# Attention sums that run backward over the columns, and a residual input that is streamed instead of gathered

## The chip, the cores and the metric

The kernel runs on one core of a Trainium2 chip. The metric is the device time of one execution in microseconds (us); the median of three runs counts. Engines: PE is TensorE (PEld its weight loads), DVE VectorE, ACT ScalarE, POOL GpSimd, and SP the sync engine, which here only issues DMAs. A queue is the in-order instruction stream of one engine.

## What is computed

Four graph layers on 50,000 nodes with 256 features; there are 50,000 edges, sorted by destination `dst`, so that the edges into one node are a contiguous run.

```python
x = layernorm(x + L0(x))   # two hops: msg = segment_sum(norm * h[src], dst), relu, h @ W.T + b
x = layernorm(x + L1(x))   # attention: alpha = a_src.h[src] + a_dst.h[dst] + sum(relu(edge_attr @ We) * h[dst])
                           # softmax over each dst run, out = segment_sum(h[src] * attn, dst)
x = layernorm(x + L2(x))   # attention: e = leaky_relu(eh[src] + ee + et[dst]), softmax, segment_sum
x = layernorm(x + L3(x))   # filt = silu(rbf @ Wf1) @ Wf2, msg = x[dst] * filt, agg = segment_sum(msg, src),
                           # two dense layers, batch norm over all nodes
```

## The kernel before

**Layout.** Edges lie in a grid of P = 128 partitions and C = 392 columns: a partition holds 392 consecutive edges. A node's row is kept in DRAM at the place of one edge of its run (nodes without edges take the places of the other edges of the runs). Flags per edge tell the place in a run: `isfirst`, `islast`, `same` (equal to the edge before it), `follows` (equal to the edge after it).

**Stages.** They run one after the other, each in a block of its own that ends with a wait of all engines: setup (degrees, index lists), `hop_edges(0)`, `hop_nodes` (second hop, W product, layernorm; writes X1 and the table T1), `attention_nodes(1)` (writes X2, T2, ET), `attention_nodes(2)` (writes X3), `filter_edges`, `update_nodes`, `finish_nodes`.

**The attention stages.** A tile is G = 4 columns, so there are N = 98 tiles. Before, both attentions go forward over the columns (`cols_of(t)` is columns 4t to 4t+3), while `hop_nodes` goes backward. A forward running sum is complete on the *last* edge of a run, so results of the attentions lie at last edges, and those of `hop_nodes` at first edges. Hence attention 1, which needs its input row x next to its result, gathers it through an index: `take` on POOL issues four indirect DMAs a tile through `turn_i` (L1357). Attention 2 reads x with one direct DMA a tile from SP (`load_nodes`, L1321), since its input already lies at last edges. POOL issues, for each tile of attention 1, in this order: four gathers of `rows` by source (L1345), four of `rowsd` by destination (L1351), four of `xt` for the tile before (L1357, `every([(gather, 0), (gather_owners, 0), (take, 1)])`). Each indirect DMA brings 128 rows, one to each partition.

Every engine has an order written out by hand, each entry being (stage, lag in tiles):

```python
PE   every([(tabulate, TABLE), (encode, ENC), (add_residual, NODE), (turn_x, SHIFT)])
DVE  every([(score, SCORE), (combine, NODE), (ln_shift, SHIFT), (invert_weights, NODE), (add, ADD), (cut_weights, NODE),
            (mix, NODE), (join, NODE), (ln_stats, NODE), (ln_measure, NODE)])
SP   every([(load_attr, 0), (clear, 0), (keep_sums, 3)])        # lags: ENC 0, SCORE 1, ADD 2, NODE 3, SHIFT 4, TABLE 5
```

On PE a tile is: `encode` (psE from attr, L1374; one bank, free again when DVE has made enc, L1523), `add_residual` (psRes from the bias and xt, L1382 and L1384; one bank), `turn_x` (psX in two halves, each copied to xT by ACT before the next, L1394 and L1444), `tabulate` (psV, L1402). On DVE it begins with enc (L1523), which waits for `rowsd` and for psE, and ends with ln_measure (L906); the join L1591 waits for psRes. Rings: four buffers of rows and sums (NR), three of xt, z, xo, attr and rowsd.

**Setup's end.** DVE makes index lists in a long chain (`link`: each instruction waits for the one before). When the last is made, SP writes `degs` into table XT (L726), and `hop_edges(0)` can begin; its first POOL instructions fetch `brow` (L776). In `hop_edges(0)` DVE makes further lists between tiles (`turns_of_rows`, L188 to L203).

Of the kernel before, what the change touches and what calls it, by code (L numbers as in the profile page):

```python
# [18 lines left out]
P = 128  # L19
D = 256  # L20
# [62 lines left out]
def build(nc, N, x, src, dst, dst_prev, dst_next, ew, rbfT, attr3T, attr64T, w0T, b0, w1T, w1, a1, encW, bias1,  # L83
# [46 lines left out]
    with ExitStack() as keep:  # L130
# [4 lines left out]
        index_i, input_i, turn_i = sb("index_i", [P, 3, C], I32), sb("input_i", [P, C], I32), sb("turn_i", [P, C], I32)  # L135
        isfirst, notfirst, islast, notlast, follows = [sb(n, [P, C]) for n in ("isfirst", "notfirst", "islast", "notlast", "follows")]
        fix_sum, fix_half, fix_i = sb("fix_sum", [P, 1]), sb("fix_half", [P, 1]), sb("fix_i", [P, 1], I32)
        tail_i, start_e = sb("tail_i", [P, 1], I32), sb("start_e", [P, 1], I32)
        fix_t, first_f = sb("fix_t", [P, 1], I32), sb("first_f", [P, 1])
# [3 lines left out]
        first_e, pcol, cols = sb("first_e", [P, 1], I32), sb("pcol", [P, 1]), sb("cols", [P, C])  # L143
# [3 lines left out]
        ident, before, earlier, chain, chainT, penT = [sb(n, [P, P]) for n in ("ident", "before", "earlier", "chain", "chainT", "penT")]  # L147
# [16 lines left out]
        rowid, dst_f, brow, carried_r = listing_sb("rowid", [P, C]), listing_sb("dst_f", [P, C]), listing_sb("brow", [P, 2, XW]), listing_sb("carried_r", [P, C])  # L164
# [23 lines left out]
        def turns_of_rows(e, link):  # L188
            link(e.tensor_copy(tail_i[:], brow[:, 1, D + 3:D + 4]))
            link(e.tensor_tensor(dst_f[:], rowid[:], isfirst[:], ALU.mult))  # L190
            link(e.tensor_copy(dst_f[:, 0:1], brow[:, 0, D + 2:D + 3]))
            link(e.tensor_tensor_scan(carried_r[:], same[:], dst_f[:], 0.0, ALU.mult, ALU.add))
            link(e.tensor_copy(dst_i[:], carried_r[:]))
            link(e.tensor_tensor(carried_r[:], carried_r[:], rowid[:], ALU.subtract))
            link(e.tensor_scalar(carried_r[:], carried_r[:], -1.0, None, ALU.add))
            link(e.tensor_tensor(carried_r[:], carried_r[:], islast[:], ALU.mult))
            link(e.tensor_tensor(carried_r[:], carried_r[:], rowid[:], ALU.add))
            link(e.tensor_scalar(carried_r[:], carried_r[:], 1.0, None, ALU.add))
            link(e.tensor_copy(turn_i[:], carried_r[:]))
            link(e.tensor_scalar(dst_f[:], rowid[:], first_f[:], None, ALU.is_equal))  # L200
            link(e.tensor_tensor(dst_f[:], dst_f[:], carried_r[:], ALU.mult))
            link(e.tensor_reduce(first_f[:], dst_f[:], AX, ALU.add))
            link(e.tensor_copy(fix_t[:], first_f[:]))  # L203

        def setup():
            with ExitStack() as ctx:
# [53 lines left out]
                firsts, lasts = tmp("firsts", [P, C]), tmp("lasts", [P, C])  # L260
# [59 lines left out]
                with nc.Block() as block:  # L320
# [34 lines left out]
                    def _(e):  # L355
# [19 lines left out]
                        link(e.tensor_scalar(notlast[:], islast[:], -1.0, 1.0, ALU.mult, ALU.add))  # L375
                        link(e.tensor_scalar(pen[:], same[:], -1.0, -NONE, ALU.add, ALU.mult))

                        e.memset(follows[:, C - 1:C], 0.0)
                        link(e.memset(penw[:], NONE))
                        for h in range(H):  # L380
                            by_head = penw[:, 0:C // QA * H * (QA + 1)].rearrange("p (t h g) -> p t h g", h=H, g=QA + 1)
                            link(e.tensor_copy(by_head[:, :, h, 1:QA + 1], pen[:].rearrange("p (t g) -> p t g", g=QA)))
                        link(e.memset(unit[:], 1.0))
                        link(e.tensor_scalar(number[:], cols[:], low[:], -OUT, ALU.add, ALU.add))
                        link(e.tensor_copy(follows[:, 0:C - 1], same[:, 1:C]))
# [9 lines left out]
                        link(e.tensor_scalar(penT[:], chainT[:], -1.0, -NONE, ALU.add, ALU.mult))  # L395
# [135 lines left out]
                with nc.Block() as block:  # L531

                    clamped, rooted, based, carried = sem("clamped"), sem("rooted"), sem("based"), sem("carried")
                    DEG, NUMBER, LEAD, ROW = 3, 8, 17, 26

                    @block.vector
                    def _(e):
# [26 lines left out]
                        link(e.tensor_scalar(lasts[:], number[:], base[:], -1.0, ALU.add, ALU.add))  # L564
                        link(e.tensor_tensor(lasts[:], lasts[:], has[:], ALU.mult))
# [55 lines left out]
                with nc.Block() as block:  # L621
# [5 lines left out]
                    ids, r1, r2 = tmp("ids", [P, C]), tmp("r1", [P, C]), tmp("r2", [P, C])  # L627
# [6 lines left out]
                    def _(e):  # L634
# [96 lines left out]
        def hop_edges(hop):  # L731
# [3 lines left out]
            with ExitStack() as ctx:  # L735
# [9 lines left out]
                with nc.Block() as block:  # L745
# [52 lines left out]
                    def _(e):  # L798
# [30 lines left out]
                        def list_rows(i, s):  # L829
# [5 lines left out]
                            elif rest == 7 and t == 11:  # L835
                                e.wait_ge(bounded, 32)
                                turns_of_rows(e, link)
# [1297 lines left out]
```

## Time and profile before

| | |
|---|---|
| median of three runs | 6938.64 us (6932.25 to 6943.95) |
| the profiled execution | 6938.97 us, span 6937.2 us |
| setup, hop_edges(0), hop_nodes | 0 to 590, 590 to 1125, 1125 to 2188 us |
| attention 1 | 2188.7 to 3736 us, 98 tiles, with its correction to 3770 |
| attention 2 | 3770 to 4780 us, 98 tiles |
| filter, update, finish | 4806 to 5612, 5612 to 6430, 6430 to 6937 us |
| busy over the whole span | PE 73%, DVE 79%, ACT 50%, POOL 58% |

Since the stages follow each other with a wait of all engines between them, a share over the whole span says little; each stage has to be read for itself. Times of a stage are measured from the start of the span.

### The profile page before, as it was taken

The numbers are of one execution on the slowest core, as the hardware profiler recorded it, in microseconds if no ns is written. First come the engines' busy times: TensorE is split into PE (matmuls) and PEld (weight loads), VectorE is DVE, ScalarE is ACT, GpSimd is POOL, SyncE is SP. The second block draws the span as 40 slices with busy tenths as digits, with TensorE's granted clock in tenths as the row PEclk, the third lists the DMA queues.
The fourth block names the chain that finished last, engine by engine and source line by source line (L and its number), as shares of the span: only waits on it lengthen the run. The fifth ranks groups of instructions, "written<-read, shape, count | busy, mean of one in ns | idle before, by whom it ended". The sixth has DMA issues, their size and how long they took to land. (4 is left out here: it accounts for less than half of the span.)

```text
span 6937.2 us, 82611 instructions
## 1 busy us (share of the span) xinstructions
PE 5075.5 (73%) x19558; PEld 3375.8 (49%) x19558; DVE 5495.8 (79%) x15789; ACT 3450.6 (50%) x9241; POOL 3993.9 (58%) x3957
## 2 busy tenths in 40 slices
PE   6940003999996887888886666666999989999444
PEld 3520002777774444444443222223777768888222
DVE  7996766888885787878785999997999966666676
ACT  3613675777774444444442222223555534444788
POOL 5924776777775777777773333332777720000677
PEclk9975556999997778887776555556999999999555
DMA  9958898999995777777774777774888877777899
GB/s 308 406 203 171 289 318 269 315 311 311 313 310 196 250 251 251 255 252 255 252 253 155 230 226 229 231 229 140 136 137 138 137 195 256 256 257 256 278 315 306
DMA packets 962802, 1707.82 MB, mean 246 GB/s; under 512 B 219641, under 2 KB 478445, under 8 KB 962195
## 3 DMA queue, kind: packets, MB, share of 16 engines
q1 hardware_dynamic: 538130, 905.31, 38.8%
q0 software_dynamic: 207808, 479.25, 28.3%
q10 hardware_dynamic: 216384, 317.98, 12.5%
q8 instruction: 166, 2.72, 0.2%
q14 instruction: 314, 2.56, 0.1%
HBM read 860.71 MB, written 892.73 MB: 253 GB/s over the span
## 5 line engine op out<-in xcount | busy, mean ns | idle before, releaser
L1345 POOL DMA_INDIRECT rows<-T,index_i x784 | 745.6, 951 | 712.0 <-DVE sums L1564 496.0
L933 ACT ACTIVATE xo<-z,shift,rsd 128x256 f32<-128x256 f32 x1568 | 828.8, 587 | 356.4 <-DVE shift L927 342.8
L2011 POOL DMA_INDIRECT xt<-X,node_i x392 | 370.8, 946 | 949.5 <-POOLq L2081 825.9
L1384 PE MATMUL psRes<-xt,ident 128*128 128x512 f32 x784 | 732.2, 1034 | 0.0
L1758 POOL DMA_INDIRECT A<-comb,ai x392 | 617.6, 1575 | 182.1 <-ACT comb L1820 119.9
L1402 PE MATMUL psV<-w2s,xT 128*128 128x272 f32 x1568 | 511.6, 485 | 124.6 <-ACT xT L1444 66.1
L899 DVE BATCH_NORM_STATS2 row_stats<-z 128x6 f32<-128x256 f32 x1568 | 570.5, 416 | 6.8
L1402 PEld LDWEIGHTS psV<-w2s,xT 128*128 128x128 f32 x1568 | 354.2, 236 | 267.5 <-ACT xT L1444 94.4
L1351 POOL DMA_INDIRECT rowsd<-T,dst_i x392 | 396.5, 1012 | 119.4 <-issue 118.8
L771 POOL DMA_INDIRECT rows<-XT,src_i x392 | 392.4, 1001 | 121.5 <-issue 108.5
L1012 POOL DMA_INDIRECT xt<-in_x,input_i x392 | 385.3, 983 | 119.5 <-issue 118.9
L912 ACT ACTIVATE sd<-mean_var,epsc 128x4 f32<-128x4 f32 x196 | 58.3, 297 | 794.7 <-DVE mean_var L906 794.7
L1006 POOL DMA_INDIRECT rows<-S,index_i x392 | 382.0, 974 | 122.6 <-issue 118.0
L1382 PE MATMUL psRes<-b3s,ones 3*128 3x512 bf16 x392 | 207.6, 530 | 329.9 <-DVE z L1591 329.9
L1357 POOL DMA_INDIRECT xt<-X,turn_i x392 | 371.1, 947 | 119.4 <-issue 118.8
L2023 PE MATMUL psN<-ident,ht 128*128 128x128 f32 x784 | 217.7, 433 | 283.5 <-ACT ht L2038 283.5
L876 PE MATMUL psC<-sums,chainT 128*128 128x256 f32 x2 | 1.2, 697 | 562.0 <-PEq L745 562.0
L1148 PE MATMUL psV<-w1s,xT 128*128 128x272 f32 x1568 | 396.5, 396 | 18.2 <-ACT tt L1100 17.7
L1134 PE MATMUL psZ<-w0s,rT 128*128 128x256 f32 x1568 | 395.5, 396 | 0.0
L1920 PE MATMUL psH<-aT,wu1s 128*128 128x256 f32 x1568 | 372.7, 381 | 0.0
L1787 PE MATMUL psF<-wf2s,hid 128*128 128x256 f32 x1568 | 372.4, 381 | 0.0
L1920 PE MATMUL psO<-hid,wu2s 128*128 128x256 f32 x1568 | 370.2, 379 | 0.0
(447 smaller groups left out, 13735.7 us busy)
## 6 DMA issues: line engine op xcount, KB each, us to landing
S<-sums SPq DMA_DIRECT2D x196, 544.0 KB, 4.3
A<-wide_zero SPq DMA_DIRECT2D x196, 512.0 KB
S<-sums SPq DMA_DIRECT2D x392, 256.0 KB, 3.8
X<-xo ACTq DMA_DIRECT2D x196, 512.0 KB, 4.1
T<-tt ACTq DMA_DIRECT2D x196, 280.0 KB, 4.7
T<-tt ACTq DMA_DIRECT2D x98, 544.0 KB, 3.8
XT<-in_x SPq DMA_DIRECT2D x1, 50176.0 KB
XE<-xe SPq DMA_DIRECT2D x196, 256.0 KB, 3.5
```

The source lines that it names most:

```text
L771: e.indirect_dma_start(rows[s][:, k, :], None, table, bass.IndirectOffsetOnAxis(ap=at_i[:, c:c + 1], axis=0))\
L899: ins = e.bn_stats(row_stats[s][:, k, :], z[s][:, k, :])
L933: ins = e.activation(y[s][:, k, :], z[s][:, k, :], ACT.Identity, bias=shift[s][:, k, :], scale=rsd[s][:, k, :])
L1012: e.indirect_dma_start(xt[t % NH][:, k, :], None, x.rearrange("p c d -> (p c) d"), bass.IndirectOffsetOnAxis(ap=input_i[:, column(t, k)], ...
L1134: mm = e.matmul(psZ[t % 2][:, k * D:(k + 1) * D], rT[t % NS][:, k, m * P:(m + 1) * P], w0s[:, m, :], start=False, stop=k == G - 1 and m == ...
L1148: mm = e.matmul(psV[k][:, 0:DW], xT[t % NS][:, k, m * P:(m + 1) * P], w1s[:, m, :], start=m == 0, stop=m == K - 1)
L1345: e.indirect_dma_start(rows[t % NR][:, k, :], None, table, bass.IndirectOffsetOnAxis(ap=at_i[:, column(t, k)], axis=0))\
L1351: e.indirect_dma_start(rowsd[t % NX][:, k, :], None, T1, bass.IndirectOffsetOnAxis(ap=dst_i[:, column(t, k)], axis=0))\
L1384: mm = e.matmul(psRes[:, at].rearrange("p (g d) -> p g d", g=2), ident[:], xt[t % NX][:, half * 2:half * 2 + 2, :], start=False, stop=True)
L1402: mm = e.matmul(psV[k % 2][:, 0:DW], xT[t % NT][:, k, m * P:(m + 1) * P], w2s[:, m, :], start=m == 0, stop=m == K - 1)
L1758: e.indirect_dma_start(A[q % len(A)], bass.IndirectOffsetOnAxis(ap=ai[s][:, k, :], axis=0), comb[s][:, k, :], None, compute_op=ALU.add).th ...
L1920: mm = e.matmul(ps[:, n, :], w[:, m, n * P:(n + 1) * P], a[s][:, m, :], start=m == 0, stop=m == K - 1)
```

## The change

Both attentions now go backward over the columns (`cols_of(t)` is columns C-4(t+1) on), with the scans, the running sum and the carried maximum turned round (`same` and `follows`, first and last of a tile change places). Results lie on a run's first edge in all stages. So attention 1's `take` is gone, and `load_nodes`, one direct DMA a tile on SP, stands in its place with lag 1. The lists for it (`turn_i`, `fix_t`, `first_e`, `lasts`, `tail_i`, `notlast`) are gone from setup and `hop_edges(0)`, as is one of three columns of `index_i`. `filter_edges` goes forward over the columns, as it now spreads a node's row from the first edge of a run to the later ones.

```diff
-        def turns_of_rows(e, link):
-            link(e.tensor_copy(tail_i[:], brow[:, 1, D + 3:D + 4]))
+        def owners_of_rows(e, link):
             link(e.tensor_tensor(dst_f[:], rowid[:], isfirst[:], ALU.mult))
-            link(e.tensor_copy(dst_f[:, 0:1], brow[:, 0, D + 2:D + 3]))
+            link(e.tensor_copy(dst_f[:, 0:1], brow[:, D + 2:D + 3]))
             link(e.tensor_tensor_scan(carried_r[:], same[:], dst_f[:], 0.0, ALU.mult, ALU.add))
             link(e.tensor_copy(dst_i[:], carried_r[:]))
-            link(e.tensor_tensor(carried_r[:], carried_r[:], rowid[:], ALU.subtract))
...
-            link(e.tensor_copy(fix_t[:], first_f[:]))
...
-                        link(e.tensor_scalar(notlast[:], islast[:], -1.0, 1.0, ALU.mult, ALU.add))
...
-                        link(e.tensor_tensor(at_first[:], in_first[:], islast[:], ALU.mult))
-                        link(e.tensor_tensor(near[:], number[:], at_first[:], ALU.mult))
-                        link(e.tensor_reduce(base[:], near[:], AX, ALU.add))
-                        link(e.tensor_scalar(first_e[:], base[:], OUT, None, ALU.add))
-                        link(e.tensor_scalar(first_f[:], base[:], OUT, None, ALU.add))
...
-                        link(e.tensor_scalar(lasts[:], number[:], base[:], -1.0, ALU.add, ALU.add))
-                        link(e.tensor_tensor(lasts[:], lasts[:], has[:], ALU.mult))
...
-                        link(e.tensor_tensor(r2[:], lasts[:], ids[:], ALU.add))
-                        link(e.tensor_tensor(r2[:], r2[:], empty[:], ALU.subtract))
-                        link(e.tensor_copy(node_i[:], r2[:]))
+                        link(e.tensor_copy(node_i[:], r1[:]))
                         link(e.tensor_copy(degs[:, :, 2], r1[:]))
-                        link(e.tensor_copy(degs[:, :, 3], r2[:]))
...
                         if not hop:
-                            for j, c in enumerate((0, C - 1)):
-                                e.indirect_dma_start(brow[:, j, :], None, XT, bass.IndirectOffsetOnAxis(ap=dst_i[:, c:c + 1], axis=0)).then_inc(bounded, 16)
+                            e.indirect_dma_start(brow[:], None, XT, bass.IndirectOffsetOnAxis(ap=dst_i[:, 0:1], axis=0)).then_inc(bounded, 16)
...
-                gathered, attred, taken = stage_of("gathered", NR, G), stage_of("attred", NX, 1), stage_of("taken", NX, G if layer == 1 else 1)
+                gathered, attred, taken = stage_of("gathered", NR, G), stage_of("attred", NX, 1), stage_of("taken", NX, 1)
...
                 def cols_of(t):
-                    return bass.ds(t * G, G)
+                    return bass.ds(C - (t + 1) * G, G)
...
                         if layer == 1:
-                            every([(load_attr, 0), (clear, 0), (keep_sums, 3)])
+                            every([(load_attr, 0), (load_nodes, 1), (clear, 0), (keep_sums, 3)])
...
-                        def take(t):
-                            hold(e, *ran(residual, t - NX))
-                            for k in range(G):
-                                e.indirect_dma_start(xt[t % NX][:, k, :], None, xin, bass.IndirectOffsetOnAxis(ap=turn_i[:, column(t, k)], axis=0))\
-                                    .then_inc(arrival(taken, t), 16)
-
                         if layer == 1:
-                            every([(gather, 0), (gather_owners, 0), (take, 1)])
+                            every([(gather, 0), (gather_owners, 0)])
...
-                                ins = e.tensor_tensor_scan(all_t[:, ::-1, h], follows[:, ::-1], own_t[:, ::-1, h], 0.0, ALU.mult, ALU.add)
+                                ins = e.tensor_tensor_scan(all_t[:, :, h], same[:], own_t[:, :, h], 0.0, ALU.mult, ALU.add)
...
-                            link(e.tensor_tensor_scan(flat(mx[s][:]), pw, flat(lg[s][:]), 0.0, ALU.add, ALU.max))
+                            link(e.tensor_tensor_scan(flat(mx[s][:])[:, ::-1], pw[:, ::-1], flat(lg[s][:])[:, ::-1], 0.0, ALU.add, ALU.max))
                             hold(e, *ran(maxed, t - NR))
-                            link(e.tensor_tensor_scan(flat(mb[s][:])[:, ::-1], nxt[:, ::-1], flat(mx[s][:])[:, ::-1], 0.0, ALU.add, ALU.max))
...
+                            link(e.tensor_tensor_scan(flat(mb[s][:]), nxt, flat(mx[s][:]), 0.0, ALU.add, ALU.max))
...
                         def take(i, s):
-                            c = bass.ds(C - (i * NS + s + 1) * G, G)
+                            c = bass.ds((i * NS + s) * G, G)
```

## Rows read from the trace of the kernel before

**Rows 1.** Windows by stage: busy us, count; granted clock, DMA share, GB/s

```profile
2188.70:3736.00 1547.30, 1251.07 (x3724) 713.71 (x3724) 1201.02 (x2953) 657.67 (x1961) 1139.08 (x1176) 0.77 0.75 245
2400.00:3600.00 1200.00, 988.58 (x2976) 562.83 (x2976) 957.77 (x2353) 526.27 (x1568) 913.20 (x942) 0.79 0.78 253
...
3770.00:4780.00 1010.00, 655.11 (x1372) 272.81 (x1372) 952.76 (x2757) 278.75 (x784) 373.05 (x391) 0.54 0.69 224
...
6430.00:6937.00 507.00, 217.71 (x784) 139.74 (x784) 355.37 (x1378) 438.92 (x982) 370.77 (x392) 0.50 0.94 305
```

**Rows 2.** Groups of POOL's instructions by line, 2400 to 3600 us

```profile
L1351 POOL DMA_INDIRECT rowsd<-T,dst_i x316 | 321.4, 1017 | 96.3 <-issue 96.0 <-DVE diff L1545 0.3
L1357 POOL DMA_INDIRECT xt<-X,turn_i x313 | 296.4, 947 | 95.3 <-issue 94.7 <-PE psRes L1384 0.6
L1345 POOL DMA_INDIRECT rows<-T,index_i x313 | 296.3, 947 | 95.3 <-issue 95.3
```

**Rows 3.** Waits, 2400 to 3600 us: total, times, longest

```profile
DVE enc L1523 <- DMA rowsd<-T,dst_i: 190.0, 76, 5.4
...
DVE z L1591 <- PE psRes L1384: 10.6, 9, 2.9
```

**Rows 4.** Timeline of DVE, one tile of attention 1

```profile
3007.60 1.23 DVE L1523 TENSOR_TENSOR enc<-psE,rowsd 128x1024 f32<-128x1024 f32 x1 [3.13 <-DMA rowsd<-T,dst_i]
...
3019.86 0.38 DVE L906 BATCH_NORM_AGGREGATE mean_var<-row_stats 128x2 f32<-128x6 f32 x4
...
3023.35 1.23 DVE L1523 TENSOR_TENSOR enc<-psE,rowsd 128x1024 f32<-128x1024 f32 x1 [3.11 <-DMA rowsd<-T,dst_i]
```

**Rows 5.** Windows, six consecutive tiles of PE, each from psE to psE

```profile
2507.59:2524.31 16.72, 15.31 (x39) 8.95 (x38) 12.31 (x31) 6.77 (x20) 12.70 (x14) 0.59 0.73 240
2524.31:2536.99 12.68, 11.28 (x39) 6.28 (x38) 9.19 (x19) 6.76 (x20) 9.62 (x11) 0.87 0.83 284
2536.99:2550.28 13.29, 11.27 (x39) 6.57 (x38) 11.10 (x30) 6.66 (x20) 10.24 (x11) 0.87 0.83 270
2550.28:2565.56 15.28, 13.73 (x39) 8.16 (x38) 12.83 (x31) 6.68 (x20) 11.83 (x12) 0.66 0.76 252
2565.56:2582.34 16.78, 15.37 (x39) 8.97 (x38) 13.72 (x37) 6.87 (x20) 12.61 (x14) 0.59 0.73 239
2582.34:2595.72 13.38, 11.54 (x39) 6.30 (x39) 10.08 (x25) 7.26 (x22) 10.08 (x11) 0.87 0.85 279
```

**Rows 6.** Timeline of PE, the two waits inside the second of these tiles

```profile
2531.75 0.66 PE L1394 MATMUL psX<-ident,xo 128*128 128x128 f32 x4 [0.73 <-ACT xT L1444]
2533.09 4.02 PE L1402 MATMUL psV<-w2s,xT 128*128 128x272 f32 x16 [0.67 <-ACT xT L1444]
```

**Rows 7.** DMA view, 2400 to 3600 us: queues of POOL, SP; issues

```profile
q0 software_dynamic: 45143, 131.09, 38.6%
...
q1 hardware_dynamic: 23092, 85.44, 17.6%
...
rowsd<-T,dst_i POOLq DMA_INDIRECT x316, 4.5
```

**Rows 8.** Groups of DVE by line and form: the two scans, both attentions

```profile
L1541 DVE TENSOR_TENSOR_SCAN mx<-penw,lg 128x40 f32<-128x40 f32 x196 | 47.7, 243 | 6.8
L1543 DVE TENSOR_TENSOR_SCAN mb<-penw,mx 128x40 f32<-128x40 f32 x196 | 47.7, 243 | 6.7
```

**Rows 9.** By line: removed instructions of setup, durations min/median/max in ns

```profile
L405 DVE TENSOR_TENSOR at_first<-in_first,islast x1: 568/568/568, 41.9 to 41.9; 128x392 f32<-128x392 f32 x1
...
L694 DVE COPY degs<-r x1: 520/520/520, 546.3 to 546.3; 128x392 f32<-128x392 f32 x1
```

**Rows 10.** DMA view 500 to 590 us: issue, size, landing

```profile
XT<-degs SPq DMA_DIRECT2D x1, 1568.0 KB, 38.7
```

**Rows 11.** Timeline of POOL at the start of hop_edges(0)

```profile
588.83 0.95 POOL L776 DMA_INDIRECT brow<-XT,dst_i  x1 [0.30 <-issue]
```

**Rows 12.** Waits, 590 to 1117 us (hop_edges(0))

```profile
POOL rows L771 <- DVE sums L852: 13.1, 36, 2.4
```

More of the change, by code:

```diff
@@ L146, in build @@
         penw = sb("penw", [P, (C // QA * H + 1) * (QA + 1)])
-        ident, before, earlier, chain, chainT, penT = [sb(n, [P, P]) for n in ("ident", "before", "earlier", "chain", "chainT", "penT")]
+        ident, before, earlier, chain, chainT, penC = [sb(n, [P, P]) for n in ("ident", "before", "earlier", "chain", "chainT", "penC")]
         epsc = sb("epsc", [P, 1])
@@ L394, in _ @@
                         link(e.tensor_copy(chainT[:], psT[:]))
-                        link(e.tensor_scalar(penT[:], chainT[:], -1.0, -NONE, ALU.add, ALU.mult))
+                        link(e.tensor_scalar(penC[:], chain[:], -1.0, -NONE, ALU.add, ALU.mult))
                         e.wait_ge(folds, 1)
@@ L835, in list_rows @@
                             elif rest == 7 and t == 11:
-                                e.wait_ge(bounded, 32)
-                                turns_of_rows(e, link)
+                                e.wait_ge(bounded, 16)
+                                owners_of_rows(e, link)
                         def mix(i, s):
@@ L1232, in attention_nodes @@
         def attention_nodes(layer):
-            table, at_i = (T1, index_i[:, 1, :]) if layer == 1 else (T2, index_i[:, 2, :])
+            table, at_i = (T1, T2)[layer - 1], index_i[:, 1, :]
             xin, xout = (X1, X2) if layer == 1 else (X2, X3)
@@ L1427, in keep_max @@
                             hold(e, *came(kept, t - NR))
-                            e.copy(sums[t % NR][:, :, VW:SW], mb[t % NR][:, :, 1:G + 1].rearrange("p h g -> p g h")).then_inc(signal(maxed, 0), 1)
+                            e.copy(sums[t % NR][:, :, VW:SW], mb[t % NR][:, :, 0:G].rearrange("p h g -> p g h")).then_inc(signal(maxed, 0), 1)
                         def apply(t):
@@ L1599, in attention_nodes @@
                     banks.close()
-                    end = sums[(N - 1) % NR][:, G - 1, :]
+                    end = sums[(N - 1) % NR][:, 0, :]
                     own = rows[0][:, 0, 0:SW]
@@ L1682, in _ @@
                         e.wait_ge(turned, 1)
-                        link(e.tensor_tensor(mall, psM[:], penT[:].rearrange("p (h q) -> p h q", h=1).to_broadcast([P, H, P]), ALU.add))
+                        link(e.tensor_tensor(mall, psM[:], penC[:].rearrange("p (h q) -> p h q", h=1).to_broadcast([P, H, P]), ALU.add))
                         link(e.tensor_reduce(mc[:], mall, AX, ALU.max))
@@ L1854, in spread_rows @@
                             hold(e, *done(cut, i, s))
-                            for k in reversed(range(G)):
-                                c = C - (i * NS + s + 1) * G + k
-                                last = rows[s][:, k + 1, :] if k < G - 1 else rows[(s - 1) % NS][:, 0, :] if i + s else tail[:]
-                                ins = e.scalar_tensor_tensor(rows[s][:, k, :], last, notlast[:, c:c + 1], rows[s][:, k, :], ALU.mult, ALU.add)
-                                if k:
+                            for k in range(G):
+                                c = (i * NS + s) * G + k
+                                last = rows[s][:, k - 1, :] if k else rows[(s - 1) % NS][:, G - 1, :] if i + s else head[:]
+                                ins = e.scalar_tensor_tensor(rows[s][:, k, :], last, notfirst[:, c:c + 1], rows[s][:, k, :], ALU.mult, ALU.add)
+                                if k < G - 1:
                                     ins.then_inc(csteps, 1)
-                                    e.wait_ge(csteps, (i * NS + s) * (G - 1) + G - k)
+                                    e.wait_ge(csteps, (i * NS + s) * (G - 1) + k + 1)
                             ins.then_inc(signal(spread_, s), 1)
```

95 lines of the change are left out of this document (43 added, 52 removed).

## The prediction

> **What bounds the kernel now.** I first read the windows by stage, because the stages are separated by a wait of all engines and only what bounds one inside itself counts. The change moves work mainly in attention 1. There POOL is busy for 913 of 1200 us, which looks like slack beside PE's 989 [rows 1]. The groups by line of POOL show that it isn't: beside their 321.4, 296.4 and 296.3 us busy stand 96.3, 95.3 and 95.3 us "issue", time in which POOL waited for nothing [rows 2]. The six add up to 1201 us for a stretch of 1200: POOL issues one gather after the other without a pause. The 942 gathers give 1.275 us each, so twelve, one tile's, give 15.3 us; the stretch holds 1200 / 15.3 = 78.4 tiles.
>
> The waits say who suffers: DVE waits 190.0 us for `rowsd` and 10.6 us for psRes [rows 3]. The timeline of DVE shows one tile of it: enc starts at 3007.60, the tile's last instruction ends at 3020.24, that is after 12.64 us, and then DVE stands for 3.11 us until `rowsd` has landed [rows 4]. Over the stretch DVE needs 15.3 x (1200 - 200.6) / 1200 = 12.7 us a tile.
>
> The third row to read is PE's, since its busy time depends on its clock. Over the stretch it is busy 988.58 / 78.4 = 12.6 us a tile at a mean granted clock of 0.79 [rows 1]. I cut six consecutive tiles out, from psE to psE [rows 5]. Where PE was busy for 11.28 of 12.68 us the granted clock was 0.87; where it was busy for 15.31 of 16.72 and 15.37 of 16.78 us it was 0.59: the same work, more of it at 1.2 GHz and less at 2.4. In all these three PE is without work for only 1.40 us, and the timeline says for what: 0.73 and 0.67 us for ACT's copies of psX to xT, which turn up in each tile whatever POOL does [rows 6]. So PE's own tile is 12.7 us at best and 16.8 at worst. Now that is hidden: POOL's 15.3 lies between.
>
> **The change, part by part.**
>
> *`take` goes.* Four of POOL's twelve gathers a tile go, with their issue: (296.4 + 95.3) / 78.4 = 5.0 us. POOL's floor becomes 10.3 us a tile [rows 2]. Nothing is queued behind them any more, so gathers of `rows` and `rowsd` start earlier; they are held only by the rings (four and three tiles), and 10.3 us of issue plus 4.5 us to landing [rows 7] fit into that. DVE's wait for `rowsd` should vanish.
>
> *`load_nodes` comes, on SP.* Its DMA of 512 KB moves what the four gathers moved. It waits for psRes of the tile three before; queued behind it on SP are `clear`, for which nobody waits before the stage ends, and `keep_sums` of the tile three back, which frees a sums buffer only needed a tile and more later. I cost this wait at nothing; the cover is those rings. If PE fell over a tile behind, the store would be late by the excess, and then DVE's `add`.
>
> *DMA engines.* The traffic a tile stays: 253 GB/s x 15.3 us = 3.9 MB, at a share of 0.78 [rows 1], so 11.9 us of the engines' time. POOL's queue took 38.6% for 131.09 MB, SP's 17.6% for 85.44 MB [rows 7], 3.5 against 2.5 us per MB, so the moved part gets no dearer. The finish stage reaches a share of 0.94 [rows 1]; at that, 11.9 us would be a floor of 12.7 us a tile. It isn't above DVE's.
>
> For this part the Trainium skill has a rule that speaks against it (DMA: Bandwidth & Descriptors, "Issuing engines are not separate DMA queues"): whoever issues, the same 16 engines do the transfers, and spreading them saves only the issuing time, usually small beside the transfer. By that rule the change would give next to nothing. The trace agrees on the engines and disagrees on "small": here issue alone fills POOL [rows 2], and so the sum goes by the rows.
>
> *What bounds then.* POOL 10.3, DVE 12.7, DMA 11.9 to 12.7, PE between 12.7 and 16.8. So PE, and the question is how its tiles mix. Three ways from the rows. (a) The present busy time and the turns which can't go: 12.6 + 1.4 = 14.0 us. (b) The six tiles, during which PE hardly waited (busy 78.5 of 88.13 us, six times 1.4 is 8.4): 14.7 us; they begin with a slow one. (c) The last five of them: 71.41 / 5 = 14.3 us. PE and DVE wait for each other once a tile (psE and psRes have one bank each), which adds, not subtracts. I take 14.2 us, between (a) and (c). Bounds: 12.7 (DVE) and 15.0 (over (b), 0.3 for mutual waits).
>
> Attention 1 has 98 tiles; the first two don't wait for POOL in this way. 96 x (15.3 - 14.2) = 105.6 us. At the bounds 250 and 29 us.
>
> *Turned order.* The two scans of a tile, one in rising and one in falling order, take 243 ns both [rows 8], so turning each round costs nothing, and the longer scans I take as free too (eight in all, once). The other instructions keep their shapes. Attention 2, which DVE fills (953 of 1010 us) [rows 1], and the filter issue the same numbers of the same things: 0, bounded by 5 us either way for row order in DRAM.
>
> *Setup.* Eleven instructions of DVE's chain go: `notlast` and five for `first_e`/`first_f` in the first block, two for `lasts` in the third, and three for `r2` ahead of the table, of 0.15 to 0.57 us each as by their rows, such as 568 and 520 ns [rows 9], 5.0 us in sum, and 5.4 with 0.04 us of link between. They lie on the path: all wait for the chain, then for the write of `degs`, 38.7 us [rows 10], then hop_edges begins. One `brow` gather at POOL's start goes: 0.95 + 0.30 = 1.25 us [rows 11]. Together 6.7 us; if another engine covered the first block, 4.
>
> *hop_edges(0).* Eleven list instructions fewer, some 4.7 us of DVE. POOL paces that stage and waits for DVE only 13.1 us in all of it [rows 12]: 0, at most 4. The narrower copy of the indexes on ACT: 0.
>
> **Sum.** 105.6 + 5.4 + 1.25 = 112 us, from the profiled execution's 6938.97: 6827 us. That execution is 0.3 us from the median of the runs, so no correction.
>
> **Rivals.**
>
> *PE's clock rises, and DVE is the bound.* With less waiting PE would stay at 2.4 GHz, as in the tiles of 12.68 us at 0.87 [rows 5]. Tile 12.7 to 13.2: 96 x 2.6 + 7 = 257 down to 209 us, so 6682 to 6730. For: PE's pauses shrink. Against: tiles with only 1.4 us of pause had 0.59 as well, two of the three. Chance 0.17. The Trainium skill (TensorE: Matmul & The Clock Gate, "Part 1: The HAM clock gate") says that the throttled state is the default and activity releases it, which would lead here; the rows agree only in part, as a PE 92% busy was at 0.59.
>
> *Hardly anything comes of it.* Mutual waits of PE and DVE, bursts of SP's three large DMAs (1.5 MB together) that delay `rowsd`, so a tile of 14.8 to 15.25: 55 to 12 us, 6884 to 6927. For: (b). Against: POOL gets 5 us of room a tile. Chance 0.15.
>
> *Slower: the slow tile repeats itself.* PE's slow tile makes DVE and ACT late, their copies keep PE's pauses where they are, and the clock stays low. All tiles at 16.8 would cost 96 x 1.5 - 7 = 137 us: 7076. It decides from a mean of 15.37 us, that is when 65% of the tiles are slow ones and the rest at 12.7. Against: the slow tile at 2507 was followed by the best one, the one at 2565 by 13.38 [rows 5]. Chance 0.04.
>
> *The change does nothing here* (the order of gathers bound by something else than POOL's issue, or the setup alone counts): within 14 us of 6939. Rows 2 leave little for it: 0.02.
>
> **Numbers.** Forecast (tile 13.2 to 14.8) 0.62: 6730 to 6884; the others as above. The range 6690 to 6900 leaves out the lower edge of the first rival, half of the second, and the last two, about 2 in 10. A measurement tells about 0.2% (14 us) from no change. Faster by more than that 0.93, within it 0.03, slower 0.04.
>
> **What the profile after would show.** POOL in attention 1: gathers with real waits between, 10.3 us a tile. DVE's wait for `rowsd` gone, in its place psRes or psE (PE): right; or no waits: the first rival. Stage length 1547 - 106 = 1441 us. PE's clock near 0.79, its pauses mostly 0.7 us. `degs` issued about 5 us earlier. Attention 2, filter, update and finish as long as before within 5 us. I'd be wrong if psRes waited for `xt` (SP late), if `rowsd` still ended DVE's waits (landing slower than 4.5 us), or if the mix of PE's tiles came out another than 14.2.

## The result: 3.3% faster, twice what was forecast

The changed kernel takes 6706.26 us (median of 4 runs, 6694.51 to 6725.12) against 6937.11 us of the kernel before in the same session: ratio 0.9669, 95% interval 0.9645 to 0.9693, or 231 us less. The forecast was 6827 us, 112 us less. The profiled execution took 6702.98 us, with a span of 6701.3 us.

Where the time went, from the start of one stage to the start of the next in both traces (a stage begins with its first gather, the last three with their first work):

| stage | before, us | after, us | difference | forecast |
|---|---|---|---|---|
| setup, to the first gather of hop_edges(0) | 590.1 | 582.9 | -7.2 | -6.65 |
| hop_edges(0) | 535.7 | 533.3 | -2.5 | 0, at most -4 |
| hop_nodes | 1062.9 | 1062.5 | -0.5 | 0 |
| attention 1 with its correction | 1579.9 | 1346.5 | -233.4 | -105.6 |
| attention 2 | 1037.8 | 1038.1 | +0.3 | 0, within 5 |
| filter, update, finish | 2130.7 | 2138.1 | +7.4 | 0, within 5 each |

Setup and attention 1 are the change; the last line is no more than executions differ by, as the filter stage took 808.6 to 819.3 us in four traces of kernels that are the same there (after, e0, e1 and e3 below). The windows of the stage, of its middle and of attention 2 in the changed kernel (us, busy us and count of PE, PEld, DVE, ACT, POOL, then granted clock, DMA share, GB/s) answer to [rows 1]:

```profile
2178.00:3492.00 1314.00, 1082.20 (x3724) 642.71 (x3724) 1185.04 (x2954) 658.85 (x1961) 829.06 (x784) 0.88 0.87 288
2400.00:3300.00 900.00, 757.63 (x2658) 451.05 (x2656) 840.07 (x2095) 468.90 (x1400) 595.84 (x559) 0.91 0.91 300
3525.00:4538.00 1013.00, 652.97 (x1372) 271.20 (x1372) 954.09 (x2759) 278.72 (x784) 374.43 (x392) 0.54 0.69 224
```

Two things changed in the middle of attention 1. DVE is now busy for 840 of 900 us: it sets the pace. And PE's granted clock rose from 0.79 to 0.91, although PE now does a tile in 12.93 us instead of 15.29 (the mean of 95 intervals between enc instructions, the measure of a "tile" from here on). That is 10.9 us busy a tile, where [rows 1] gave 12.6: the same matmuls got shorter.

POOL's groups in that stretch, beside [rows 2]:

```profile
L1321 POOL DMA_INDIRECT rows<-T,index_i x279 | 331.2, 1187 | 219.0 <-DVE sums L1535 155.3 <-issue 63.7
L1327 POOL DMA_INDIRECT rowsd<-T,dst_i x280 | 264.7, 945 | 85.3 <-issue 85.3
```

Eight gathers a tile instead of twelve, and for the first time a real wait: POOL stands 155 us until DVE has freed a buffer. Before, it waited for other engines less than 1 us in the whole stretch [rows 2]. The waits of the same stretch, beside [rows 3]:

```profile
PE psX L1364 <- ACT xT L1414: 54.8, 70, 1.4
PE psV L1372 <- ACT xT L1414: 46.5, 69, 0.7
...
DVE z L1562 <- PE psRes L1354: 23.3, 10, 3.8
```

DVE's 190.0 us for `rowsd` are gone. It waits for PE only ten times in 70 tiles, six of them for 3.3 to 3.8 us and four for under 0.8. Cutting PE's tiles out as in [rows 5] shows where the long ones come from. First four tiles in a row, then a slow pair and the tile after it:

```profile
2415.70:2428.20 12.50, 9.82 (x39) 5.96 (x38) 11.98 (x31) 6.64 (x20) 8.50 (x9) 1.00 0.93 306
2428.20:2440.70 12.50, 9.84 (x39) 5.97 (x38) 11.98 (x31) 6.63 (x20) 8.49 (x9) 1.00 0.96 309
2440.70:2453.30 12.60, 11.20 (x39) 6.63 (x38) 12.08 (x31) 6.77 (x20) 8.60 (x9) 0.86 0.91 308
2453.30:2465.80 12.50, 9.91 (x40) 5.99 (x39) 11.98 (x31) 6.64 (x20) 8.51 (x9) 1.00 0.95 310
2679.10:2694.30 15.20, 13.80 (x40) 8.50 (x39) 14.61 (x39) 6.87 (x20) 10.47 (x11) 0.66 0.91 301
2694.30:2711.20 16.90, 15.20 (x39) 8.86 (x39) 12.89 (x33) 6.77 (x20) 9.04 (x9) 0.60 0.76 245
2711.20:2723.90 12.70, 11.30 (x40) 6.30 (x39) 8.64 (x21) 6.76 (x20) 8.53 (x8) 0.87 0.78 245
```

There is a tile that the six of [rows 5] did not contain: the whole of it at 2.4 GHz, PE busy for 9.82 us. Its cadence, 12.5 us, is then DVE's (busy 11.98 us, and the short gaps between linked instructions). Of the 84 tiles in the middle of the stage 42 are of this kind; before, none was. Nine of the 97 intervals between enc instructions take over 14 us, of the kind of 15.3 to 16.8 us that was common before, and they make the mean 12.93 instead of 12.53.

The two small forecasts in setup came out as worked out. The last copy into `degs` starts 5.9 us earlier (540.37 against 546.3; 5.4 forecast), and the write of `degs` takes the same 38.7 us as in [rows 10]. One `brow` gather is left, followed at once by the first gather of the stage:

```profile
581.44 1.17 POOL L752 DMA_INDIRECT brow<-XT,dst_i  x1 [184.28 <-PEq L722]
582.90 0.95 POOL L748 DMA_INDIRECT rows<-XT,src_i  x1 [0.30 <-issue]
```

### The profile page after: what moved, and what is told of

The parts are those of the page before. It is cut to its first block and busy times, and to the rows that moved or that the text cites. A ratio compares the mean times of both kernels' runs of the same rounds, so it can differ in the third digit from the quotient of the medians.

```text
span 6701.3 us, 82294 instructions
## 1 busy us (share of the span) xinstructions
PE 4902.4 (73%) x19558; PEld 3298.1 (49%) x19558; DVE 5472.0 (82%) x15767; ACT 3451.3 (52%) x9241; POOL 3677.1 (55%) x3564
## 3 DMA queue, kind: packets, MB, share of 16 engines
q10 hardware_dynamic: 216384, 317.98, 12.8%
## 5 line engine op out<-in xcount | busy, mean ns | idle before, releaser
L1321 POOL DMA_INDIRECT rows<-T,index_i x784 | 832.5, 1062 | 886.2 <-DVE sums L1535 697.9
L1354 PE MATMUL psRes<-xt,ident 128*128 128x512 f32 x784 | 677.2, 960 | 0.0
L1372 PE MATMUL psV<-w2s,xT 128*128 128x272 f32 x1568 | 434.9, 430 | 119.7 <-ACT xT L1414 66.1
L1327 POOL DMA_INDIRECT rowsd<-T,dst_i x392 | 371.0, 946 | 119.4 <-issue 119.4
L1372 PEld LDWEIGHTS psV<-w2s,xT 128*128 128x128 f32 x1568 | 306.8, 205 | 230.8 <-ACT xT L1414 91.0
L485 POOL TENSOR_SCALAR mask<-rows,part 128x128 bf16<-128x128 f32 x392 | 307.8, 789 | 82.4 <-POOLq L308 53.2
```

What stands on the lines that cost most here:

```text
L1321: e.indirect_dma_start(rows[t % NR][:, k, :], None, table, bass.IndirectOffsetOnAxis(ap=at_i[:, column(t, k)], axis=0))\
L1354: mm = e.matmul(psRes[:, at].rearrange("p (g d) -> p g d", g=2), ident[:], xt[t % NX][:, half * 2:half * 2 + 2, :], start=False, stop=True)
L1372: mm = e.matmul(psV[k % 2][:, 0:DW], xT[t % NT][:, k, m * P:(m + 1) * P], w2s[:, m, :], start=m == 0, stop=m == K - 1)
```

## The experiments

All are timed against the kernel before on the same chip; its medians were 6938.13 us (beside e0, e1, e3, e4), 6942.21 us (beside e2, e5, e6, e7, on another chip) and 6940.59 us (beside e8 to e11). Where kernels of different sessions are compared, the ratio to it is the safer number. One row of windows is shown of each, the stretch 2400 to 3300 us, with columns as above. "Pause" is the time a tile in which PE is not busy, (900 - PE busy) x tile / 900; for the kernel before both come from the stretch 2400 to 3600 us of [rows 1].

| kernel | tile, us | clock | pause, us | total, us |
|---|---|---|---|---|
| before [rows 1] | 15.29 | 0.79 | 2.7 | 6938 |
| e1 backward, gathered | 15.23 | 0.80 | 2.7 | 6928.0 |
| e6 three columns gathered | 14.00 | 0.85 | 2.3 | 6812.7 |
| e5 two columns gathered | 12.81 | 0.92 | 2.0 | 6700.0 |
| after (profile of the result, e0) | 12.93, 12.96 | 0.91, 0.89 | 2.0, 1.9 | 6706.3, 6695.9 |
| e2 forward, streamed | 12.95 | 0.89 | 2.0 | 6704.1 |
| e7 DVE without its reduce | 12.82 | 0.84 | 1.4 | 6681.5 |
| e4 encode between halves | 13.68 | 0.86 | 2.0 | 6771.6 |
| e8 e1 and 128 rows | 15.23 | 0.90 | 3.8 | 6930.1 |
| e3 128 rows | 12.53 | 0.99 | 2.6 | 6663.6 |
| e10 32 rows | 12.56 | 0.98 | 2.5 | 6669.2 |
| e11 128 rows of zeros | 12.56 | 0.99 | 2.7 | 6672.1 |
| e9 e7 and 128 rows | 11.34 | 0.99 | 1.6 | 6553.1 |

**Is it the streaming, and is it repeatable?** e0 is the changed kernel once more, unchanged.

> The changed kernel once more, for its spread and for a second profile. Theory A (the clock rose, DVE sets the tile at 12.5 us, a few slow tiles of 15 to 19 us remain): median near 6706 us, cadence of enc in attention 1 12.8 to 13.1 us, fewer than 15 of 98 tiles slow, and the runs differ by the number of slow tiles, some 4 us each. Theory B (the profile caught a lucky mix, the usual mix is the 14.2 us of my forecast): a second profile with a cadence near 14.

```profile
2400.00:3300.00 900.00, 766.35 (x2640) 456.43 (x2641) 834.34 (x2085) 465.92 (x1392) 592.34 (x557) 0.89 0.90 299
```

6695.9 us (5 runs, 6692.07 to 6718.77), ratio 0.9646 (0.9633 to 0.966). Theory A: the second profile has a tile of 12.96 us, and 11 of its 97 intervals take over 14 us. Attention 1 takes 1355.5 us in it, against 1346.5 in the first, so a single profile tells the length of this stage to some 9 us. The profiled run, 6718.77, is the longest of the five; that the shorter ones have fewer slow tiles is likely, but no trace counts them.

e1 is the changed kernel with `take` back on POOL:

```diff
-                            every([(load_attr, 0), (load_nodes, 1), (clear, 0), (keep_sums, 3)])
+                            every([(load_attr, 0), (clear, 0), (keep_sums, 3)])
...
-                            every([(gather, 0), (gather_owners, 0)])
+                            every([(gather, 0), (gather_owners, 0), (take, 1)])
```

> The changed kernel, but POOL again gathers xt, four indirect DMAs a tile (the index is the edge's own row, so the same rows come in); everything else goes backward as in the changed kernel. Theory A and my forecast agree: the streaming is what counts, POOL issues twelve gathers at 1.275 us again, tile 15.3 us, attention 1 back at 1580 us, 6706 + 233 = 6939 us, or 6932 with the shorter setup; the clock of attention 1 back near 0.79. Rival (the turned order itself brought a part, by row order in DRAM): attention 1 clearly under 1570 us, total under 6915.

```profile
2400.00:3300.00 900.00, 739.83 (x2250) 419.87 (x2248) 720.91 (x1774) 395.55 (x1180) 684.00 (x710) 0.80 0.78 254
```

6928.0 us (10 runs, 6915.06 to 6934.76), ratio 0.9984 (0.9974 to 0.9993). The tile is back at 15.23 us, the clock at 0.80. The total is 4 us below the lower of my two numbers. Attention 1 takes 1568.5 us against 1579.9 before, which is 1.5 us past the mark of 1570 that I had set for the rival, while the total is not under its 6915. So the turned order itself may bring some 10 us there, no more; the totals leave 3 for it (10 us below the kernel before, 7 of which are setup's).

e2 is the other half, the kernel before with only the streaming:

```diff
-                            every([(load_attr, 0), (clear, 0), (keep_sums, 3)])
+                            every([(load_attr, 0), (load_nodes, 1), (clear, 0), (keep_sums, 3)])
...
-                            every([(gather, 0), (gather_owners, 0), (take, 1)])
+                            every([(gather, 0), (gather_owners, 0)])
```

> The kernel before with one part of the change alone: load_nodes on SP in place of take on POOL, everything else forward and all index lists kept. Without the turned order it reads the residual rows at the runs' last edges, where attention 1's input does not lie, so its result is another; the work is the same. Theory A (the streaming is the whole gain of attention 1): cadence 12.9 us, clock 0.87, attention 1 some 233 us shorter, total 6937 - 226 to 6937 - 233, so 6704 to 6713. My forecast's mix of 14.2 us would give 6831. Rival (the turned order carries part of it): above 6725.

```profile
2400.00:3300.00 900.00, 763.58 (x2647) 452.01 (x2646) 836.25 (x2091) 468.40 (x1395) 594.09 (x558) 0.89 0.90 299
```

6704.1 us (6684.43 to 6711.5), ratio 0.9648 (0.963 to 0.9667). Attention 1 takes 1346.9 us, as in the changed kernel (1346.5). The streaming is the whole gain there; turning the order is what puts the input rows where the streaming reads them.

**Does the clock follow the pace?** e5 and e6 let POOL gather two or three of the four columns of `xt` and stream the rest, so that POOL's issue sets the tile at 12.75 and 14.03 us. Both take a semaphore stage `part_taken` for the gathered part; e5 is shown, e6 has TAKE = 3:

```diff
+                TAKE = 2
...
-                            e.dma_start(xt[t % NX][:], nodes(xin)[:, cols_of(t), :]).then_inc(arrival(taken, t), 16)
+                            n = TAKE if layer == 1 else 0
+                            e.dma_start(xt[t % NX][:, n:G, :], nodes(xin)[:, bass.ds(C - (t + 1) * G + n, G - n), :]).then_inc(arrival(taken, t), 16)
...
+                            for k in range(TAKE):
+                                e.indirect_dma_start(xt[t % NX][:, k, :], None, xin, bass.IndirectOffsetOnAxis(ap=turn_i[:, column(t, k)], axis=0))\
+                                    .then_inc(arrival(part_taken, t), 16)
```

> The changed kernel, with two of the four columns of xt gathered by POOL and the other two streamed: POOL then issues 10 gathers a tile, 10 x 1.275 = 12.75 us, just above DVE's 12.53. If the clock rises because PE's pauses got short: cadence 12.8 to 13.2 us, clock 0.86 to 0.9, total 6706 to 6730. If PE's tiles take 14.2 us in the mix whenever something delays them: 6780 or more.

```profile
2400.00:3300.00 900.00, 756.71 (x2692) 453.39 (x2692) 849.62 (x2126) 474.79 (x1417) 676.70 (x712) 0.92 0.92 305
```

> The changed kernel, with three of the four columns of xt gathered by POOL: 11 gathers, 11 x 1.275 = 14.03 us a tile, about the tile that my forecast had. Theory A (the granted clock follows the pace: the shorter PE's pauses, the higher): cadence 14.0 to 14.1, total 6706 + 98 x 1.1 = 6814, and a granted clock between 0.80 and 0.87, some 0.83 to 0.85. Rival (pauses don't matter, only the kind of work does): clock 0.87 as in the changed kernel. Rival of my forecast (PE at this pace has a mix near 14.2 and binds): cadence 14.3 or more.

The window and two waits of e6:

```profile
2400.00:3300.00 900.00, 752.91 (x2454) 438.34 (x2453) 779.01 (x1931) 431.65 (x1290) 684.15 (x709) 0.85 0.85 277
```

```profile
DVE enc L1506 <- DMA rowsd<-T,dst_i: 69.3, 37, 5.2
...
DVE z L1575 <- PE psRes L1367: 18.4, 10, 3.8
```

e5 took 6700.0 us (6688.91 to 6703.19; ratio 0.9653, 0.9637 to 0.967), e6 6812.7 us (6808.99 to 6814.08; ratio 0.9815, 0.9799 to 0.9831). Both tiles are POOL's gathers times 1.275 us, to 0.06 us. e6 is my forecast put to the test: with a tile of 14.0 us PE should have been the bound at 14.2. It isn't: DVE waits for `rowsd` again, that is for POOL, and PE keeps up at a clock of 0.85. Where POOL sets the pace, the clock goes 0.79, 0.85, 0.92 as the tile goes 15.3, 14.0, 12.8. The time that PE needs isn't a property of PE alone: with these same matmuls, a shorter tile made it faster.

**Is it PE's pauses?** e4 puts encode between the two halves of turn_x, into a wait for ACT's copy:

```diff
-                            every([(tabulate, TABLE), (encode, ENC), (add_residual, NODE), (turn_x, SHIFT)])
+                            every([(tabulate, TABLE), (add_residual, NODE), (lambda t: turn_x(t, 0), SHIFT), (encode, ENC), (lambda t: turn_x(t, 1), SHIFT)])
...
-                                   (rectify, ENC), (copy_turned, SHIFT), (root, NODE)])
+                                   (lambda t: copy_turned(t, 0), SHIFT), (rectify, ENC), (lambda t: copy_turned(t, 1), SHIFT), (root, NODE)])
```

> The changed kernel, with PE's order turned: the first half of turn_x, then encode, then the second half, so that encode lies in the 0.7 us in which PE waited for ACT's copy of xT. PE's idle time of 1.4 us a tile should fall to 0.7 or less. If pauses let the clock fall: clock above 0.87, slow tiles fewer, up to 38 us less than the changed kernel (6668). If PE's order makes enc late (encode now stands behind add_residual, which waits for DVE's cut_weights of the same turn): DVE waits for psE, tile above 13 us, 6710 to 6800. No effect: 6706 within 13.

```profile
2400.00:3300.00 900.00, 768.62 (x2503) 471.76 (x2504) 803.53 (x1979) 440.98 (x1318) 561.88 (x528) 0.86 0.83 283
```

```profile
PE psV L1373 <- ACT xT L1415: 68.4, 66, 1.1
PE psX L1365 <- ACT xo L909: 63.0, 66, 1.3
DVE enc L1494 <- ACT psE L1388: 60.5, 66, 1.7
```

6771.6 us (6771.17 to 6776.29), ratio 0.9758 (0.9745 to 0.9772): some 76 us slower than e0. All three waits come once in each of the 66 tiles: the pause was moved, not filled. PE's first half of turn_x needs ACT's xo, xo needs DVE's shift, and DVE's enc now needs the psE that stands behind that half. A loop over three engines closes at 13.68 us with none of them full. It is the mutual wait that the expectation named, by way of ACT; the kernel tells nothing about pauses.

e7 takes DVE's 1.22 us reduction of enc away (the term with edge_attr is left out of the logits):

```diff
-                                link(e.tensor_reduce(d[:], e4, AX, ALU.add))
-                                link(e.tensor_tensor(d[:], d[:], rows[s][:, :, VW:SW], ALU.add))
+                                link(e.tensor_tensor(d[:], own[:, :, VW:SW], rows[s][:, :, VW:SW], ALU.add))
```

> The changed kernel without DVE's sum over enc's features (the term with edge_attr is left out of the logits), which is 1.22 us of DVE's tile: DVE needs 11.3 us. If DVE set the pace of the changed kernel and PE keeps up: cadence 11.4 to 11.7 us, total 6706 - 98 x 1.3 = about 6580. If PE binds just below DVE (its tile 9.9 us busy at full clock + 1.4 pauses + 0.4 us for each us at the low clock, so 11.3 at full clock and 11.9 to 12.3 at 0.9): cadence 11.9 to 12.3, total 6610 to 6650. If DVE was no bound: no change.

```profile
2400.00:3300.00 900.00, 798.86 (x2677) 480.42 (x2676) 764.38 (x2045) 477.02 (x1407) 607.98 (x566) 0.84 0.90 303
```

```profile
DVE z L1561 <- PE psRes L1354: 101.0, 51, 5.3
```

6681.5 us (6654.59 to 6699.63), ratio 0.9612 (0.9584 to 0.9641). That is 14 us below e0 by the medians and 24 by the ratios, where I had expected 46 at least. PE became the bound: DVE waits for it in 51 of 70 tiles. And the idea that short pauses are enough to keep the clock up fell: PE has the shortest pauses of all kernels, 1.4 us a tile, and a clock of 0.84, below the 0.91 of the changed kernel.

**Is it the kind of matmul?** The timeline of PE in one slow tile of the changed kernel, and two windows of it, show where the low clock sits (start, duration, instruction, count; psX and psV stand for x's transposes and the table's product):

```profile
2694.26 1.99 PE L1344 MATMUL psE<-encs,attr 4*128 4x256 f32 x8
2696.09 0.38 PE L1352 MATMUL psRes<-b3s,ones 3*128 3x512 bf16 x1
2696.40 2.00 PE L1354 MATMUL psRes<-xt,ident 128*128 128x512 f32 x2
...
2704.61 6.66 PE L1372 MATMUL psV<-w2s,xT 128*128 128x272 f32 x16 [0.67 <-ACT xT L1414]
```

```profile
2694.30:2696.50 2.20, 2.20 (x11) 1.56 (x10) 2.06 (x6) 1.05 (x4) 0.51 (x1) 1.00 0.62 164
2696.55:2710.10 13.55, 11.85 (x25) 6.68 (x26) 9.78 (x25) 5.23 (x15) 8.53 (x8) 0.50 0.84 277
```

psE's eight matmuls contract over 4 of the 128 rows of the array. They still run at 2.4 GHz here; the clock falls to 1.2 GHz right behind them. The psRes matmuls right behind them are the ones that vary most. Their group before, in the changed kernel, and in e3 (which follows), 2400 to 3300 us:

```profile
L1384 PE MATMUL psRes<-xt,ident 128*128 128x512 f32 x234 | 195.4, 931 | 0.0
```

```profile
L1354 PE MATMUL psRes<-xt,ident 128*128 128x512 f32 x280 | 194.0, 781 | 0.0
```

```profile
L1355 PE MATMUL psRes<-xt,ident 128*128 128x512 f32 x288 | 162.1, 645 | 0.0
```

e3 widens encode to 128 rows, of which 124 have zero weights. The products and the number of matmuls stay the same:

```diff
-                KA = 4 if layer == 1 else attr64T.shape[0]
+                KA = P if layer == 1 else attr64T.shape[0]
...
+                    wide_w = ctx.enter_context(sbuf("wide_w", [P, D], F32))
...
-                        weights = encs if layer == 1 else fes
+                        weights = wide_w if layer == 1 else fes
...
+                            e.memset(wide_w[:], 0.0).then_inc(csteps, 1)
+                            e.wait_ge(csteps, 1)
+                            e.tensor_copy(wide_w[0:4, :], encs[:])
```

> The changed kernel, with encode contracting over all 128 partitions (weights of the 124 other rows are zero) instead of 4; same output, same instruction count on PE. It tells what the remaining slow tiles come from. Theory A1 (a matmul that uses four of 128 rows does little for the clock, so that the stretch of psE lets it fall): granted clock of attention 1 up from 0.87 to 0.95 or more, slow tiles gone, cadence 12.53 instead of 12.93 us, so 98 x 0.4 = 38 us less than the changed kernel: about 6668. Theory A2 (only pauses count, the number of rows does not): clock and time as in the changed kernel, 6706 within 13 us.

```profile
2400.00:3300.00 900.00, 710.97 (x2731) 444.29 (x2732) 862.16 (x2158) 474.39 (x1439) 612.12 (x575) 0.99 0.93 309
```

```profile
2505.66 1.89 PE L1345 MATMUL psE<-wide_w,attr 128*128 128x256 f32 x8
2507.48 0.38 PE L1353 MATMUL psRes<-b3s,ones 3*128 3x512 bf16 x1
2507.79 1.13 PE L1355 MATMUL psRes<-xt,ident 128*128 128x512 f32 x2
```

6663.6 us (5 runs, 6659.0 to 6670.29), ratio 0.9603 (0.959 to 0.9617); no run of e0 beside it is as fast. Clock 0.99, tile 12.53 us, and no interval between enc instructions over 12.9 us. The psE matmuls themselves take what they took (a mean of 379 ns, 387 in the changed kernel); the two psRes ones behind them take 1.13 us, as they do in the changed kernel's tiles at full clock, and their mean falls from 781 to 645 ns. This is the fastest kernel here that leaves nothing out, and it beats both kernels of the case. The Trainium skill says (TensorE: Matmul & The Clock Gate, "LDWEIGHTS (loading the stationary operand)") that the time to load weights goes by the columns and not by the rows; the rows agree, as the widening cost nothing (a weight load of psE takes 190 ns, against 185 ns in e0).

e10 and e11 ask which part of it counts. e10 uses 32 rows (and a `wide_w` of as many); e11 has zeros in place of ones in the 124 rows of attr. Their edits to e3:

```diff
-                KA = P if layer == 1 else attr64T.shape[0]
+                KA = 32 if layer == 1 else attr64T.shape[0]
```

```diff
-                                e.memset(attr[s][:], 1.0)
+                                e.memset(attr[s][:], 0.0).then_inc(csteps, 1)
+                            e.wait_ge(csteps, 1 + NX)
+                            for s in range(NX):
+                                e.memset(attr[s][0:4], 1.0)
```

> e3 with 32 rows in place of 128: a dose. If each row in use counts: clock between 0.89 and 0.99, time between 6664 and 6696, with some slow tiles left. If only more than a few rows are needed: as e3. If only a full array helps: as the changed kernel.

> e3, with zeros instead of ones in the 124 rows of attr that meet the zero weights. If the number of rows that the instruction uses counts: as e3, 6664 within 10 us, clock 0.99. If the data in them count: clock back to 0.87 to 0.9 and 6696.

Their windows, e10 first:

```profile
2400.00:3300.00 900.00, 718.52 (x2725) 436.68 (x2725) 860.42 (x2155) 475.46 (x1435) 611.71 (x575) 0.98 0.94 308
```

```profile
2400.00:3300.00 900.00, 708.17 (x2722) 442.32 (x2723) 860.27 (x2150) 472.56 (x1434) 611.86 (x574) 0.99 0.94 308
```

6669.2 us (6662.41 to 6672.49; ratio 0.9608, 0.9592 to 0.9624) and 6672.1 us (6667.64 to 6684.17; ratio 0.9618). The middle of the stage is as in e3: 32 rows do, and it doesn't matter whether the padded rows hold ones or zeros.

**Rows or pace?** e8 is e3's edit on e1, so the tile is 15.2 us; e9 is e3's edit on e7 (again without the term with edge_attr).

> e1 (POOL gathers xt, so the tile is 15.3 us) and e3 (encode over 128 rows) together. It tells what lowers the clock at the old pace. Theory B1 (the stretch of matmuls over four rows lowers it, at any pace): granted clock of attention 1 0.97 or more although PE now waits over 5 us a tile; time as e1, 6928 within 13 us, since POOL sets the tile. Theory B2 (the long pauses lower it too): clock 0.80 to 0.92.

```profile
2400.00:3300.00 900.00, 674.27 (x2244) 399.12 (x2243) 718.45 (x1771) 390.00 (x1180) 684.47 (x708) 0.90 0.79 254
```

> e7 (DVE's sum over enc left out, the term with edge_attr missing from the logits) and e3 together. e7 gained only about 15 us, with PE as the bound (DVE waited 101 us for psRes) at a clock of 0.84. If the low clock held it: clock above 0.97, PE's tile 9.8 busy + 1.4 = 11.2 us, and then the next bound: DVE 11.3 us, or the DMA engines, whose share in e3 was 0.93 of 12.53 = 11.65 us of work a tile. So cadence 11.4 (DVE) to 12.0 (DMA), total 6664 - 98 x (0.5 to 1.1) = 6555 to 6615. If PE's 1.4 us are not all: no gain over e3, 6664.

```profile
2400.00:3300.00 900.00, 775.84 (x3008) 484.63 (x3007) 857.38 (x2299) 531.68 (x1586) 665.38 (x618) 0.99 0.98 339
```

e8 took 6930.1 us (10 runs, 6926.28 to 6943.81), as e1. The clock is 0.90, where e1 has 0.80 and e3 0.99: theory B2, both count. At the old pace the four-row stretch costs about 0.10 of the clock and the slow pace another 0.09. e9 took 6553.1 us (6549.29 to 6562.22), ratio 0.9446 (0.943 to 0.9461): against e7 the wider encode is worth 128 us by the medians and 115 by the ratios (e7's four runs lie 45 us apart). The tile is 11.34 us, DVE's own again (11.3), at a DMA share of 0.98, so the DMA engines did not bind yet where I had allowed for it. e7 and e9 have nearly the same pauses, 1.4 and 1.6 us, at clocks of 0.84 and 0.99.

The traces also record each fall of the granted clock, which tells the two causes apart. Counted from 2400 to 3300 us, by the time since psE's first matmul:

| kernel | 2.1 to 4.2 us after psE's start | elsewhere |
|---|---|---|
| before | 39 falls, 239 us at 1.2 GHz | 20 falls, 137 us |
| after | 31, 160 us | 3, 10 us |
| e7 | 44, 280 us | 4, 14 us |
| e8 | 0 | 39, 184 us |
| e3 | 0 | 6, 20 us |
| e9 | 0 | 3, 10 us |

A wide psE takes away the falls behind psE, whatever the pace. In e8 38 of the 39 others begin 7.2 to 13.9 us after psE's start, when PE has waited for ACT's copies (1.34, 0.67 and 1.84 us in its tile at 2502). The change itself took nearly all of the second kind away (137 to 10 us) and a third of the first (239 to 160 us, 191 us in e0); what is left in the changed kernel lies behind psE.

## Why the prediction was wrong

**What held.** POOL's issue bound the stage: e1, e5 and e6 issue 12, 10 and 11 gathers a tile and get 15.23, 12.81 and 14.00 us. DVE's wait for `rowsd` vanished. The streamed load on SP cost nothing, and psRes never waited long for `xt`. Setup gave 7.2 us where 6.65 were worked out. Row order and turned scans cost nothing that can be told.

**The step that failed** is the term "I take 14.2 us, between (a) and (c)" for PE's tile. It measured 12.93 us. 96 x (14.2 - 12.93) = 122 us, of the 124 us between 6827 and the profiled 6702.98. The rest nearly cancels: 6 us more in the first tiles and the correction of attention 1, 0.6 in setup and 3 in the hops, against 7.7 us more in the stages behind.

It had two faults. The first: "PE's own tile is 12.7 us at best". The best of the six tiles of [rows 5] had a clock of 0.87, not 1.00, and I read their best as the best there is. A tile at full clock needs 9.82 us and the 1.40 us of pauses of [rows 6], 11.2 us (e9's pauses are 1.6 us a tile in all); e9 shows PE keeping up with 11.34. So PE had room below DVE's 12.7. The second: all three of (a), (b) and (c) take the mix of clocks that PE had while POOL let it run once in 15.3 us, and carry it to another pace. e6 shows the mistake at nearly my own number: at 14.0 us a tile PE does not bind, because its clock has gone to 0.85. The busy time of an engine under a varying clock isn't a cost that can be added up; only the work at a known clock is.

**The rival that came true** is "PE's clock rises, and DVE is the bound", with 0.17: tile 12.7 to 13.2, 6682 to 6730 us. The time lies in my range of 6690 to 6900 us only because that range took in most of this rival, not because my sum was near. Its mechanism is confirmed, but the reason I gave ("PE's pauses shrink") is only a part: with the shorter tile the falls of the clock elsewhere than behind psE nearly went, but those behind psE mostly stayed, and e7 has the shortest pauses and 0.84. What I held against it, that tiles with only 1.4 us of pause ran at 0.59, was true and pointed at something besides pauses, namely what PE does between them: with 32 or 128 rows in psE (e3, e10, e11) the clock is 0.98 to 0.99 at this pace. The Trainium skill (TensorE: Matmul & The Clock Gate, "What's actually happening") has the clock set by how busy PE has been. By that rule e7, in which PE is busy the most (798.86 of 900 us, against 775.84 in e9 and 710.97 in e3), should have the highest clock; the rows have 0.84, 0.99 and 0.99. A low clock lengthens the busy time itself, so the fairer pair has equal shares: PE is busy for 9.82 of 12.5 us in a tile of the changed kernel at full clock, and for the same 79% in e3, yet the clock falls 34 times in the one stretch and 6 times in the other. So the measurement decides that it matters here which matmuls PE is busy with.

**The other rivals.** "Hardly anything comes of it" counted on mutual waits of PE and DVE. In the changed kernel DVE waits for PE for 23.3 of 900 us, in ten waits; e4 shows what real mutual waits look like: a tile of 13.68 us, and no engine full. "The slow tile repeats itself" has a true core, as slow tiles come in pairs, but 9 of 97 is far from the 65% from which it decides.

**What stays open.** Why the same four-row work leaves PE at 0.91 in the changed kernel and at 0.84 in e7, at nearly the same tile (12.93 and 12.82 us), isn't settled. The profiled run of e7 was the slowest of its four, but over the whole execution all four have a lower clock (0.794 to 0.802) than those beside the result (0.802 to 0.811). Why e8's pauses at a tile of 15.2 us let the clock fall and e3's at 12.5 us hardly do was not taken apart further. The bias matmuls of psRes, over 3 rows, were left as they are.

## What to carry to other kernels

Read POOL's issue time with its busy time: gathers times 1.275 us foretold four tiles to within 0.1 us. An engine with a varying clock has two prices, its work at either clock; give both as bounds, and don't carry the mix from one pace to another: when another engine lets go, the mix moves too. Before a stage is called bound by PE at a middling clock, look for matmuls over a few rows in it: padding them with zero weights costs no time on PE, and here it was worth 32 us beside the changed kernel and 115 to 128 us where PE was the bound.

## What the runs showed of the hardware

- Eight matmuls over 4 rows a tile, 1.9 to 2.0 us of 12.5, go with a mean clock of 0.89 to 0.91 in the middle of the stage; over 32 rows it is 0.98, over 128 rows 0.99, with ones or zeros in the padded rows. In the changed kernel 31 of the 34 falls of the clock between 2400 and 3300 us come 2.2 to 3.8 us after the first of these matmuls, and in e3 none.
- The same two psRes matmuls take 2.00 us in a slow tile and 1.13 us at full clock; the group's mean went from 931 over 781 to 645 ns.
- A streamed 512 KB on SP's queue moved what four gathers had moved, and the gathers that stayed did not land late: DVE's waits for `rowsd` went from 190.0 us to none. The DMA share could go on to 0.98 (e9) without a wait for it among DVE's.
